# Interleaving 32x32 and 64x64 matmuls by quadrant in a five-convolution kernel

## The chip, the cores and the metric

The kernel runs on the 8 cores of one Trainium2 chip, each core with 4 of the batch's 32 images and a whole program of its own. The metric is device time in microseconds (us) of the slowest core. The profile is of one execution, on its slowest core, core 7.

## What is computed

The reference is a chain of five 3x3 convolutions with 16 channels in and out on images of 256 x 256, and a bias at the end. Cut to what matters:

```python
x = conv(posit_round(x), posit_round(W0)) + b0           # layer 0
x = conv(relu(conv(x, w1) + b1), w2) + b2 + x            # layer 1
x = conv(relu(conv(x, w1') + b1'), w2') + b2' + x        # layer 2
h = relu(nd(rows)[..., None] * W1[0] + mlp_b1)           # layer 3: nd depends on row - column alone
x = x + (einsum('qkm,mh->qkh', h, W2) + mlp_b2).transpose(2, 0, 1)
```

The inputs are float32. In the kernel the first convolution (l = 0) multiplies bf16 values, which hold the rounded numbers; the four others (l = 1 to 4) multiply float32.

## The kernel before, in words

**Tiling.** The 128 partitions hold 16 channels of 8 things: two rows of a row pair, two columns of a column pair, and two halves `p` of a core's images. So the input lanes fall into two halves of 64 partitions (`p`), each of two quarters of 32 (`quad`, the row of the pair). The outputs fall into two halves of 64 partitions of PSUM (`z`). A pair (p, z) is a quadrant of TensorE's 128 x 128 array, 64 x 64 in size, with four 32 x 32 sub-tiles.

**Products.** With rows in pairs a 3x3 convolution of one row pair takes the pair itself (all 64 lanes of a half to 64 outputs, a 64x64 matmul, here "large") and one row of a neighbouring pair (32 lanes to 32 outputs, a 32x32 matmul, "small"). Both are done for two column shifts `dx` and two bands of the image (`BANDS`; a band is the upper or lower half of an image). So a task, a chunk of 512 columns in one layer, has 2 x 2 x 4 = 16 large matmuls, four in each quadrant, and 2 x 2 x 8 = 32 small ones, eight in each quadrant, two on each of its four sub-tiles (the two bands use different sub-tiles). Each product of a band and a half accumulates in PSUM bank 2*band + p of the task's four banks. `products` (L300 to L350) issues them.

**Order of the work.** `ORDER` (L83) is the list of all 82 tasks by step s: (1, s), (3, s-2), (0, s+1), (2, s-1), (4, s-3), written (layer, chunk). Layers 0, 2 and 4 have 16 chunks, layers 1 and 3 have 17, whose last has only 193 columns. `TURN` is a task's place in that list. TensorE works through the list; its PSUM banks alternate between two halves by TURN % 2. In a task with an odd turn all 32 small matmuls come first and then the 16 large ones, with an even turn the large ones first (L340 to L349). So the size of the tile changes once in a task, and two neighbouring tasks meet with the same size. In layer 4 `bias` (L283) puts 16 matmuls of 64x32 between the two sizes.

**Waits of TensorE.** `conv` (L374) waits for the task's source and, by `wait_for_banks(l, i, 0)`, for the first band's banks to have been read out by the task two turns before; `wait_for_banks(l, i, 1)` for the second band's banks stands inside the first part, ahead of the first matmul of band 1 (L312, L325). The last matmul of a task signals `conv_done[l]`.

**The other engines.** ScalarE (ACT) reads out layers 0 and 1 and band 0 of layer 3 (L451, L463), takes sign and magnitude of the input for the rounding (L417, L418, L428) and computes the bias' hidden values (L483). VectorE (DVE) does the rest of the rounding (L546 to L571), the residual of layer 2 (L609), band 1 of layer 3 (L599) and the result (L625). GpSimd (POOL) masks edges and copies ring rows (L695 to L721). SyncE (SP) issues loads and stores.

Of the kernel before, what the change touches and what calls it, by code (L numbers as in the profile page):

```python
# [31 lines left out]
HALF, QUAD = 64, 32  # L32
BANDS = 2
# [50 lines left out]
TURN = {t: n for n, t in enumerate(ORDER)}  # L84
# [4 lines left out]
def width_of(l, i):  # L89
    return min(BANK, FLAT - BANK * i) if l % 2 else BANK  # L90


def lower_blocks(c, band):


    return min(WB, HB + 4 * (c + 1)) if band else HB - 4 * c


def flipped(l, band, after):

    aligned = (l % 2 == 0) == after
    return band if aligned else 0
# [9 lines left out]
def build_program(nc, x, w0, ws, biases, consts, mlp, scalars, out):  # L112
    with ExitStack() as ctx:
# [156 lines left out]
        @block.tensor  # L270
        def _(pe):
            def wait_for_banks(l, i, band):

                if TURN[l, i] >= 2:
                    m, j = ORDER[TURN[l, i] - 2]
                    if m == 3 and band:
                        pe.wait_ge(read_out3_band1, j + 1)
                    elif SIGNALS[m] > 1:
                        pe.wait_ge(read_out[m], SIGNALS[m] * j + SIGNALS[m] // BANDS * (band + 1))
                    elif band == 0:  # L280
                        pe.wait_ge(read_out[m], j + 1)

            def bias(c):  # L283


                put = psum[:, TURN[4, c] % 2].rearrange("p g (r w) -> p g r w", w=WB)
                for band in range(BANDS):
                    m = lower_blocks(c, band)
                    for p in range(2):
                        for quad in range(SLOTS):  # L290
                            odd = quad % 2 ^ flipped(4, band, True)
                            lanes = slice(HALF * p, HALF * (p + 1))
                            at = QUAD * quad
                            rhs = hid[lanes, c % 2, band, odd, :, 0:m]
                            if band:
                                rhs = hid[lanes, c % 2, band, odd, :, WB - m:][:, :, ::-1]
                            pe.matmul(put[at:at + QUAD, 2 * band + p, :, 0:m], wm[lanes, :], rhs,  # L297
                                      start=False, stop=False, skip_group_check=True)

            def products(l, i, src, window):  # L300

                put = psum[:, TURN[l, i] % 2]
                big_w = w[l][:, 0:BIG].rearrange("p (b d m) -> p b d m", b=BANDS, d=2)
                small_w = w[l][:, BIG:].rearrange("p (b d m) -> p b d m", b=BANDS, d=2)
                def large(begin, end):
                    for dx in range(2):
                        lo, n, cols = window(0, dx)
                        for band in range(BANDS):  # L310
                            if begin and dx == 0 and band == 1:
                                wait_for_banks(l, i, 1)  # L312
                            for p in range(2):
                                lanes = slice(HALF * p, HALF * (p + 1))
                                for z in range(2):
                                    mm = pe.matmul(put[HALF * z:HALF * (z + 1), 2 * band + p, lo:lo + n],  # L316
                                                   big_w[lanes, band, dx], cols(src, lanes, 2 * band + z),
                                                   start=begin and dx == 0, stop=end and dx == 1, skip_group_check=True)
                    return mm

                def small(begin, end):
                    for dx in range(2):
                        for band in range(BANDS):
                            if begin and dx == 0 and band == 1:
                                wait_for_banks(l, i, 1)  # L325
                            for p in range(2):
                                for z in range(2):
                                    for quad in range(2):
                                        odd = quad ^ flipped(l, band, False)
                                        to = (1 - odd) ^ flipped(l, band, True)  # L330
                                        lanes = slice(HALF * p + QUAD * quad, HALF * p + QUAD * (quad + 1))
                                        at = HALF * z + QUAD * to
                                        lo, n, cols = window(-1 if odd else 1, dx)
                                        mm = pe.matmul(put[at:at + QUAD, 2 * band + p, lo:lo + n],  # L334
                                                       small_w[lanes, band, dx], cols(src, lanes, 2 * band + z),
                                                       start=begin and dx == 0, stop=end and dx == 1,
                                                       skip_group_check=True)
                    return mm

                if TURN[l, i] % 2:  # L340
                    small(True, False)
                    if l == 4:
                        bias(i)
                    mm = large(False, True)
                else:
                    large(True, False)
                    if l == 4:
                        bias(i)
                    mm = small(False, True)  # L349
                mm.then_inc(conv_done[l], 1)  # L350

            def to_shifted(l, i):

                n = width_of(l, i)

                def window(dr, dx):
                    f0 = max(BANK * i, PITCH if dr < 0 else 0)
                    f1 = min(BANK * i + n, HB * PITCH if dr > 0 else FLAT)
                    at = (f0 + (dr + BASE_I - 1) * PITCH + dx) % FLAT_I
                    return (f0 - BANK * i, f1 - f0,  # L360
                            lambda src, lanes, slot: src[lanes, slot, at:at + f1 - f0])

                products(l, i, t[l - 1], window)

            def to_aligned(l, c, src, ring):

                def window(dr, dx):
                    at = (4 * c) % ring + dr + 1
                    m = min(4, HB - 4 * c - dr)
                    return (0, WB * m, lambda src, lanes, slot: src[lanes, slot, at:at + m, dx:dx + WB])  # L370

                products(l, c, src, window)

            def conv(l, i):  # L374
                wait_for_banks(l, i, 0)
                if l == 0:
                    pe.wait_ge(q_ready, 1 + 2 * (i + 2))
                    to_aligned(0, i, q_rows, RING_Q)
                elif l in (1, 3):
                    if l == 1 and i == 0:  # L380
                        pe.wait_ge(weights_landed, 16 * (NCONV - 1))
                        pe.wait_ge(b_out_step, 2)
                    c = min(i, CHUNKS - 1)
                    pe.wait_ge(read_out[l - 1], c + 1)
                    if i == 0:
                        pe.wait_ge(halo_done[l - 1], 1)
                    if c >= 2:
                        pe.wait_ge(doubled[l - 1], (c + 1) // 3)
                    to_shifted(l, i)
                elif l == 2:  # L390
                    pe.wait_ge(masked[1], i + 2)
                    to_aligned(2, i, t_rows[1], RING_S)
                else:
                    pe.wait_ge(hid_ready, i + 1)
                    pe.wait_ge(masked[3], i + 2)
                    to_aligned(4, i, t_rows[3], RING_S)


            pe.wait_ge(flat_ready, 1)
            pe.wait_ge(mlp_landed, 16)  # L400
            for quad in range(SLOTS):
                mm = pe.matmul(psum[QUAD * quad:QUAD * (quad + 1), 1, 0, 0:1], wm[0:HALF, :], flat[0:HALF, :],
                               start=True, stop=True, skip_group_check=True)
            mm.then_inc(flat_done, 1)
            pe.wait_ge(cleared, 1)
            for s in range(-1, LAST + 1):
                for l, i in order_of(s):
                    conv(l, i)
# [420 lines left out]
```

## Time and profile before

| | us |
|---|---|
| time, median of 2 runs | 491.03 (490.59 and 491.47) |
| span of the profiled execution, first to last instruction, core 7 | 490.2 |
| spans of the eight cores in it | 487.2 to 490.2 |
| TensorE matmul busy | 429.8 (88% of the span) |
| VectorE busy | 326.9 (67%) |
| ScalarE busy | 276.2 (56%) |
| GpSimd busy | 89.8 (18%) |

The time that belongs to the profiled execution is its span and what lies around it: the two runs stand 0.4 and 1.3 us above the span, their median 0.8 us. Engines are called PE (TensorE matmuls), PEld (its weight loads, which overlap), DVE, ACT, POOL and SP. L316 is line 316 of the kernel. In the records each float32 matmul stands as two, with two weight loads: it goes through the array in two passes. A bf16 matmul is one pass. So a float32 task has 32 large and 64 small passes. Ends of matmuls in the records are modelled; their starts are observed.

### The profile page before, as it was taken

The numbers are of one execution on the slowest core, as the hardware profiler recorded it, in microseconds if no ns is written. First come the engines' busy times: TensorE is split into PE (matmuls) and PEld (weight loads), VectorE is DVE, ScalarE is ACT, GpSimd is POOL, SyncE is SP. The second block draws the span as 40 slices with busy tenths as digits, with TensorE's granted clock in tenths as the row PEclk, the third lists the DMA queues.
The fourth block names the chain that finished last, engine by engine and source line by source line (L and its number), as shares of the span: only waits on it lengthen the run. The fifth ranks groups of instructions, "written<-read, shape, count | busy, mean of one in ns | idle before, by whom it ended". The sixth has DMA issues, their size and how long they took to land.

```text
span 490.2 us, 16716 instructions; the slowest of 8 cores (487.2 to 490.2 us)
## 1 busy us (share of the span) xinstructions
PE 429.8 (88%) x7624; PEld 164.1 (33%) x7624; DVE 326.9 (67%) x479; ACT 276.2 (56%) x434; POOL 89.8 (18%) x154
## 2 busy tenths in 40 slices
PE   0027589697999999999999999999999999999995
PEld 0002123232334433333343333343334333334451
DVE  3999939599649687686959494949686632233414
ACT  5664685869057492929485656658483626153530
POOL 0001424311160202122120115010411111021010
PEclk9999789898989999999999999999999999999998
DMA  7422211100320505050505022231402020202014
GB/s 187 165 86 88 88 44 46 44 3 1 70 106 22 156 3 174 3 173 3 174 4 147 30 66 109 51 127 40 115 3 87 3 88 3 87 3 88 35 56 172
DMA packets 15622, 36.16 MB, mean 74 GB/s; under 512 B 2240, under 2 KB 3008, under 8 KB 15552
## 3 DMA queue, kind: packets, MB, share of 16 engines
q1 hardware_dynamic: 15552, 35.10, 22.8%
q8 instruction: 60, 0.98, 0.8%
q14 instruction: 10, 0.08, 0.1%
HBM read 18.31 MB, written 16.78 MB: 72 GB/s over the span
## 4 chain that ended last, share of the span: by engine, by line
PE 61%; DVE 25%; issue 6%; ACT 6%; DMA 1%; POOL 1%; ACTq 0%; SPq 0%; DVEq 0%; POOLq 0%
PE psum L316 35%; PE psum L334 24%; DVE t L609 6%; DVE big L558 4%; DVE rnd L562 4%; DVE x_in L560 4%; DVE x_in L546 2%; ACT sgn L417 2%; ACT x_in L418 2%; PE psum L297 2%; DVE exps L549 1%; DVE dist L556 1%; DMA x_in<-in_x 1%; ACT t L463 1%; ACT t L451 1%
## 5 line engine op out<-in xcount | busy, mean ns | idle before, releaser
L316 PE MATMUL psum<-t,w 64*64 64x512 f32 (+1 forms) x2112 | 235.8, 591 | 1.8 <-DVE t L609 1.8
L334 PE MATMUL psum<-t,w 32*32 32x512 f32 (+2 forms) x4224 | 158.1, 615 | 21.5 <-ACT t L451 5.7
L463 ACT ACTIVATE t<-psum,b 128x2048 f32<-128x2048 f32 (+35 forms) x50 | 53.2, 1098 | 156.3 <-PE psum L316 84.5
L316 PEld LDWEIGHTS psum<-t,w 64*64 64x64 f32 x2112 | 77.2, 134 | 157.9 <-issue 150.0
L334 PEld LDWEIGHTS psum<-t,w 32*32 32x32 f32 x4224 | 67.8, 105 | 98.4 <-issue 68.1
L695 POOL TENSOR_SCALAR t<-t,cst 128x4 f32<-128x4 f32 (+2 forms) x100 | 46.9, 497 | 285.6 <-ACT t L463 219.5
L483 ACT ACTIVATE hid<-logs,ml,norm 128x64 f32<-128x64 f32 (+31 forms) x256 | 89.7, 447 | 5.7 <-PE psum L316 5.7
L625 DVE SCALAR_TENSOR_TENSOR o<-psum,b_out,t 128x256 f32<-128x256 f32 (+31 forms) x126 | 51.3, 479 | 29.1 <-PE psum L316 16.8
L609 DVE SCALAR_TENSOR_TENSOR t<-psum,b,t 128x512 f32<-128x512 f32 x64 | 43.6, 743 | 28.4 <-PE psum L334 14.6
L599 DVE TENSOR_SCALAR t<-psum,b 128x1024 f32<-128x1024 f32 (+17 forms) x25 | 22.2, 913 | 50.3 <-PE psum L316 27.9
L546 DVE TENSOR_SCALAR x_in<-x_in 128x1032 f32<-128x1032 f32 (+1 forms) x34 | 23.2, 683 | 39.3 <-ACT x_in L418 39.3
L417 ACT ACTIVATE sgn<-x_in 128x1032 bf16<-128x1032 f32 (+1 forms) x34 | 34.6, 1018 | 17.7 <-DVE q L568 12.7
L428 ACT ACTIVATE dist<-exps,middle 128x1032 uint16<-128x1032 uint16 (+2 forms) x35 | 38.2, 1092 | 10.1 <-DVE exps L549 10.1
L558 DVE SCALAR_TENSOR_TENSOR big<-dist,exps 128x1032 f32<-128x1032 bf16 (+2 forms) x35 | 41.2, 1177 | 1.2
L560 DVE TENSOR_TENSOR x_in<-x_in,big 128x1032 f32<-128x1032 f32 (+1 forms) x34 | 40.3, 1186 | 1.2
L562 DVE TENSOR_TENSOR rnd<-x_in,big 128x1032 bf16<-128x1032 f32 (+1 forms) x34 | 40.3, 1186 | 1.2
L316 PE MATMUL psum<-q,wq 64*64 64x512 bf16 x256 | 18.0, 398 | 20.1 <-DVE q L568 20.1
L418 ACT ACTIVATE x_in<-x_in 128x1032 f32<-128x1032 f32 (+1 forms) x34 | 34.4, 1013 | 0.0
L451 ACT ACTIVATE t<-psum,b 128x2048 f32<-128x2048 f32 x16 | 31.4, 1964 | 3.6 <-PE psum L334 1.9
L721 POOL COPY t<-t 128x2064 f32<-128x2064 f32 x10 | 19.0, 1904 | 54.6 <-DVE t L609 48.2
L549 DVE TENSOR_SCALAR exps<-x_in 128x1032 uint16<-128x1032 uint16 (+1 forms) x34 | 23.1, 679 | 1.2
L568 DVE TENSOR_TENSOR q<-rnd,sgn 128x1032 bf16<-128x1032 bf16 (+1 forms) x34 | 23.0, 676 | 1.2
(41 smaller groups left out, 108.1 us busy)
## 6 DMA issues: line engine op xcount, KB each, us to landing
out<-o SPq DMA_DIRECT2D x64, 256.0 KB, 3.4
x_in<-in_x SPq DMA_DIRECT2D x28, 516.0 KB, 5.4
x_in<-in_x SPq DMA_DIRECT2D x6, 387.0 KB, 6.9
w<-in_w SPq DMA_DIRECT2D x4, 192.0 KB, 6.9
raw<-in_w SPq DMA_DIRECT2D x1, 192.0 KB, 2.5
cst<-in_const SPq DMA_DIRECT2D x1, 130.5 KB, 5.6
scl<-in_scalars SPq DMA_DIRECT2D x1, 1.5 KB, 5.6
ml<-in_mlp SPq DMA_DIRECT2D x1, 1.5 KB, 5.6
```

What stands on the lines that cost most here:

```text
L316: mm = pe.matmul(put[HALF * z:HALF * (z + 1), 2 * band + p, lo:lo + n], big_w[lanes, band, dx], cols(src, lanes, 2 * band + z), start=begi ...
L334: mm = pe.matmul(put[at:at + QUAD, 2 * band + p, lo:lo + n], small_w[lanes, band, dx], cols(src, lanes, 2 * band + z), start=begin and dx ...
L417: act.activation(sgn[:, u % SBUFS, 0:n], src[:, 0:n], ACT.Sign).then_inc(sgn_ready, 1)
L418: act.activation(src[:, 0:n], src[:, 0:n], ACT.Abs, scale=2.0).then_inc(mag_ready, 1)
L463: a = act.activation(t[l][:, slots, PITCH + at:PITCH + at + m], banks(l, i)[:, slots, off:off + m], ACT.Relu, bias=b[:, l:l + 1])
L483: a = act.activation(hid[:, c % 2, band, odd, r, lo:lo + m], logs[:, band, at:at + 2 * m - 1:2], ACT.Relu, scale=norm[:, 3, i:i + 1], bias ...
L558: dve.scalar_tensor_tensor(g, f.bitcast(BF16), 1.0, e.bitcast(BF16), ALU.add, ALU.mult).then_inc(big_ready, 1)
L560: dve.tensor_tensor(m, m, g, ALU.add).then_inc(tot_ready, 1)
L562: dve.tensor_tensor(rnd[:, 0:n], m, g, ALU.subtract).then_inc(rnd_ready, 1)
L609: a = dve.scalar_tensor_tensor(chunk_i(2, c)[:, n], banks_by_row(2, c)[:, n], b[:, 2:3], chunk_i(0, c)[:, n], ALU.add, ALU.add)
L625: a = dve.scalar_tensor_tensor(o_rows[:, n, :, lo:hi], banks_by_row(4, c)[:, n, :, lo:hi], b_out[:, k:k + 1], chunk_i(2, c)[:, n, :, lo:hi ...
L695: a = pool.tensor_scalar(edge, edge, cst[:, keep:keep + 1], None, ALU.mult)
```

## The change

The two helpers now issue less at a time: `large` one matmul of a given quadrant (p, z), shift and band, `small` the four matmuls of a quadrant and shift (two bands, two quarters). The order no longer depends on the turn. Each task runs four rounds, `turn` 0 and 1 by `k` 0 and 1; in a round the quadrants are gone through in the order (0,0), (0,1), (1,0), (1,1), and those with p ^ z == turn take four small matmuls, the others one large one. Then `bias` comes in layer 4, and then the eight large matmuls of the second shift. The wait for the second band's banks moves to the head of the task. The numbers of matmuls, their operands and sizes stay the same.

```diff
-                def large(begin, end):
-                    for dx in range(2):
-                        lo, n, cols = window(0, dx)
-                        for band in range(BANDS):
-                            if begin and dx == 0 and band == 1:
-                                wait_for_banks(l, i, 1)
-                            for p in range(2):
...
-                if TURN[l, i] % 2:
-                    small(True, False)
-                    if l == 4:
-                        bias(i)
-                    mm = large(False, True)
-                else:
-                    large(True, False)
-                    if l == 4:
-                        bias(i)
-                    mm = small(False, True)
+                def large(p, z, dx, band, begin, end):
+                    lo, n, cols = window(0, dx)
+                    lanes = slice(HALF * p, HALF * (p + 1))
+                    return pe.matmul(put[HALF * z:HALF * (z + 1), 2 * band + p, lo:lo + n],
+                                     big_w[lanes, band, dx], cols(src, lanes, 2 * band + z),
+                                     start=begin, stop=end, skip_group_check=True)
+
+                def small(p, z, dx, begin):
+                    for band in range(BANDS):
+                        for quad in range(2):
+                            odd = quad ^ flipped(l, band, False)
+                            to = (1 - odd) ^ flipped(l, band, True)
+                            lanes = slice(HALF * p + QUAD * quad, HALF * p + QUAD * (quad + 1))
+                            at = HALF * z + QUAD * to
+                            lo, n, cols = window(-1 if odd else 1, dx)
+                            pe.matmul(put[at:at + QUAD, 2 * band + p, lo:lo + n],
+                                      small_w[lanes, band, dx], cols(src, lanes, 2 * band + z),
+                                      start=begin, stop=False, skip_group_check=True)
+
+                wait_for_banks(l, i, 1)
+                for turn in range(2):
+                    for k in range(2):
+                        for p in range(2):
+                            for z in range(2):
+
+                                if (p ^ z) == turn:
+                                    small(p, z, k, turn == 0 and k == 0)
+                                else:
+                                    large(p, z, 0, k, turn == 0, False)
+                if l == 4:
+                    bias(i)
+                for band in range(BANDS):
+                    for p in range(2):
+                        for z in range(2):
+                            mm = large(p, z, 1, band, False, True)
                 mm.then_inc(conv_done[l], 1)
```

## Rows read from the trace of the kernel before

**Rows 1.** The page: busy times, and the chain that ended last, by engine and line.

```profile
PE 429.8 (88%) x7624; PEld 164.1 (33%) x7624; DVE 326.9 (67%) x479; ACT 276.2 (56%) x434; POOL 89.8 (18%) x154
...
PE 61%; DVE 25%; issue 6%; ACT 6%; DMA 1%; POOL 1%; ACTq 0%; SPq 0%; DVEq 0%; POOLq 0%
```

**Rows 2.** Windows, four stretches: length, then busy us of each engine, granted clock.

```profile
core 7: us, PE busy (x) PEld busy (x) DVE busy (x) ACT busy (x) POOL busy (x), PEclk, DMA share, GB/s
31.00:118.00 87.00, 66.96 (x1072) 22.60 (x1072) 72.22 (x92) 59.41 (x68) 23.02 (x29) 0.90 0.16 50
118.00:170.00 52.00, 52.00 (x896) 20.22 (x897) 35.95 (x52) 24.86 (x44) 11.46 (x16) 0.94 0.27 83
170.00:379.00 209.00, 205.03 (x3720) 78.17 (x3694) 155.18 (x226) 131.70 (x208) 39.53 (x69) 1.00 0.25 77
379.00:485.00 106.00, 105.49 (x1984) 42.87 (x1966) 38.11 (x71) 42.73 (x94) 14.78 (x32) 1.00 0.15 52
```

**Rows 3.** Chain in order of time, 386 to 440: start, us, engine and line.

```profile
388.33 1.05 PE psum L297 x32
389.38 4.39 PE psum L334 x123
393.77 7.03 PE psum L316 x64
```

**Rows 4.** Timeline of weight loads, 420 to 426: start, us, instructions, idle before.

```profile
420.51 0.25 PEld L334 LDWEIGHTS psum<-t,w 32*32 32x32 f32 x32 [0.81 <-issue]
420.97 0.10 PEld L334 LDWEIGHTS psum<-t,w 32*32 32x32 f32 x1 [0.21 <-issue]
...
424.91 0.21 PEld L316 LDWEIGHTS psum<-t,w 64*64 64x64 f32 x8 [0.84 <-issue]
425.39 0.15 PEld L316 LDWEIGHTS psum<-t,w 64*64 64x64 f32 x4 [0.28 <-issue]
425.82 0.15 PEld L316 LDWEIGHTS psum<-t,w 64*64 64x64 f32 x4 [0.28 <-issue]
```

**Rows 5.** Timeline of matmuls in narrow windows at 424.96 and 431.9.

```profile
424.37 0.60 PE L334 MATMUL psum<-t,w 32*32 32x512 f32 x2
424.91 0.66 PE L316 MATMUL psum<-t,w 64*64 64x512 f32 x4
...
431.40 0.61 PE L316 MATMUL psum<-t,w 64*64 64x512 f32 x4
431.94 0.62 PE L334 MATMUL psum<-t,w 32*32 32x512 f32 x2
```

**Rows 6.** Timeline of matmuls, windows 479.55 to 479.74 and 479.79 to 479.80.

```profile
479.06 0.76 PE L334 MATMUL psum<-t,w 32*32 32x512 f32 x8
...
479.23 0.59 PE L334 MATMUL psum<-t,w 32*32 32x512 f32 x1
479.75 0.25 PE L297 MATMUL psum<-hid,wm 64*32 64x16 f32 x9
```

**Rows 7.** Timeline of matmuls around layer 0 tasks, at 168 and at 194.

```profile
168.63 0.40 PE L316 MATMUL psum<-q,wq 64*64 64x512 bf16 x4
...
168.96 0.62 PE L334 MATMUL psum<-q,wq 32*32 32x512 bf16 x23
...
194.70 1.07 PE L316 MATMUL psum<-q,wq 64*64 64x512 bf16 x16
195.63 3.67 PE L316 MATMUL psum<-t,w 64*64 64x512 f32 x32
```

**Rows 8.** Timeline of start and end: matmuls, ScalarE at 52, VectorE after 484.

```profile
31.66 1.92 PE L316 MATMUL psum<-q,wq 64*64 64x512 bf16 x16 [20.12 <-DVE q L568]
...
39.60 3.98 PE L334 MATMUL psum<-t,w 32*32 32x512 f32 x64 [5.00 <-POOL t L713]
...
52.20 1.96 ACT L451 ACTIVATE t<-psum,b 128x2048 f32<-128x2048 f32 x1
...
484.56 2.98 DVE L625 SCALAR_TENSOR_TENSOR o<-psum,b_out,t 128x16 f32<-128x16 f32 x6 [3.60 <-PE psum L316]
```

More of the change, by code:

```diff
@@ L306, in products @@
                 small_w = w[l][:, BIG:].rearrange("p (b d m) -> p b d m", b=BANDS, d=2)
-                def large(begin, end):
-                    for dx in range(2):
-                        lo, n, cols = window(0, dx)
-                        for band in range(BANDS):
-                            if begin and dx == 0 and band == 1:
-                                wait_for_banks(l, i, 1)
-                            for p in range(2):
[L314 to L338, printed above, removed]
```

## The prediction

> **What bounds the kernel now.** I read the page first. PE is busy 88% of the span, the next engine 67%, and the chain that ended last is 61% PE [rows 1]. That is an average, so I cut the span into stretches [rows 2]. From 31 to 118 us PE works 67.0 of 87 us: the start, where layers wait for each other and for the rounding on DVE. From 118 to 485 us it is busy 52.0 + 205.0 + 105.5 = 362.5 of 367 us, 99%, while DVE has 74% in 170 to 379 and 36% after it. So for three quarters of the span the time is what TensorE needs for a task, and the question is that alone.
>
> The chain in order of time shows a task's price [rows 3]. Two tasks that meet with the same size make one piece: 64 large passes take 7.03 us, 128 small passes 4.39 us. A float32 task costs (7.03 + 4.39) / 2 = 5.71 us, one of layer 4 a further 1.05 us for its 64x32 part. Inside a large piece the weight loads come in fours, one for each quadrant, 0.43 us apart (425.39 to 425.82) [rows 4]. So one pass of 512 columns holds its tile for 0.43 us, and the four quadrants run side by side: 16 passes in a row make 6.88 of the 7.03 us. The small piece holds 8 passes for each of its 16 sub-tiles, 3.44 us, but takes 4.39: nearly 1 us for two tasks is lost because 128 small instructions come no faster than 34 ns each (4.39 / 128). This is what a mixture could win: large matmuls, few and long, would cover the slow arrival of the small ones.
>
> What decides is whether matmuls of two tile sizes can be in the array together. By the code the size changes in each of the 82 tasks, and I looked at the narrowest windows that hold one. At 424.4 the last small passes start within the row that begins at 424.37; the first large ones start at 424.91, four quadrants at once [rows 5]. At 431.4 the last four large passes start, and the first small ones at 431.94 [rows 5]. Within one size the next pass would start 0.43 us later; here it is 0.54, and the loads of the new weights have not begun before either: PEld sits idle for 0.81 and 0.84 us there (420.51, 424.91) [rows 4], against 0.28 us within one size. Better still is 479: eight small passes that start between 479.06 and 479.23 run on alone [rows 6], each sub-tile falling free 0.43 us after its own start, the first by 479.49; in the window 479.55 to 479.74 nothing new starts, and then at 479.75, 0.52 us after the last small one, the 64x32 matmuls of all tiles start together [rows 6]. The new size waits for the last matmul of the old one, wherever that runs, and then some 0.09 us more (0.52 - 0.43). I take this as the rule: one size at a time in the whole array.
>
> The Trainium skill, TensorEngine Tiling (Array Packing), section Key Properties, says that changing the tiling mode, not just the tile, drains TensorE. That speaks against this change, and rows 5 and 6 agree. Counted as nine added pauses of 0.09 us it would cost 0.8 us a task, some 55 us in all. The cost that I take is far larger, as while one size runs the quadrants that have no work of that size stand empty.
>
> **The change part by part.** Nothing is removed or added: 32 large and 64 small passes remain in a float32 task. The order is new. Written out, with S for the four small matmuls of a quadrant and L for one large one, a task is: S(00), L(01) L(10), S(11) S(00), L(01) L(10), S(11), L(00), S(01) S(10), L(11) L(00), S(01) S(10), then L(11) and the eight large ones left. That is ten groups of one size. The next task begins with S again, so each group ends with a change: ten changes a task where there was one.
>
> By the rule the groups run one after the other. A short group has two passes on each of its tiles. Small: from the first pass to the second 0.46 us (420.51 to 420.97) [rows 4], from the last start to the next size 0.52 [rows 5, 6], and some 0.02 us over four starts, 0.04 over eight: 0.99 and 1.02 us. Large: 0.48 (424.91 to 425.39) [rows 4] + 0.52 = 1.00. The 64x32 part of layer 4, such a short group already there, takes 1.05 [rows 3], so the size is right. The last group has three matmuls in quadrant (1,1), six passes: 0.48 + 4 x 0.43 + 0.52 = 2.72. In sum 2 x 0.99 + 3 x 1.02 + 4 x 1.00 + 2.72 = 11.76 us in place of 5.71. The arrival of instructions, 96 x 0.034 = 3.3 us, is now well covered, but that gain is inside the 11.76.
>
> In layer 4 the bias splits the last group: 9.04 for the first nine, 1.00, 1.05, and 0.48 + 2 x 0.43 + 0.52 = 1.86, together 12.95 in place of 6.76.
>
> Layer 0 is bf16: its 16 large passes, four on each quadrant, take 0.93 us with the change of size ahead of or behind them (194.70 to 195.63) [rows 7], so a pass is some (0.93 - 0.09) / 4 = 0.21. From its last four large starts to the first small one are 0.33 (168.63 to 168.96) [rows 7], which is a short group, and ten groups with three passes in the last make 9 x 0.33 + 0.75 = 3.7 us. Before, the 32 small ones take between 0.43 (two passes on each tile) and 1.1 (32 x 0.034); I take 0.8, the middle, and 1.7 for the task.
>
> The two tasks with 193 columns shrink with their columns but for the pauses; I take 5.4 each in place of 3.5.
>
> Over all tasks, 48 whole ones of layers 1 to 3, 16 of layer 4, two short ones and 16 of layer 0: 48 x 11.76 + 16 x 12.95 + 2 x 5.4 + 16 x 3.7 = 564 + 207 + 11 + 59 = 841 us, against 274 + 108 + 7 + 27 = 416 before.
>
> The wait for the second band moves to the head of the task. Behind it on PE stands the whole task. It is for a read-out of the task two turns before, which now has 11.8 us of the task between them, where read-outs take 2 to 3 us (1.96 for L451) [rows 8]; I cost it at nothing. If that cover were gone it would be at most such a read-out.
>
> **Sum.** PE starts its first task at 31.66 [rows 8]; nothing before it changes. Tasks: 841. The first float32 task waits 5.0 us for the first chunk's read-out and halo [rows 8], and does so still; the second waits for the read-out just before it, some 2.7 by estimate (1.96 and the signals around it [rows 8]). Waits for DVE go, since DVE has 327 us of work [rows 1] in twice the time. At the start the granted clock is at the lower level, 1.2 GHz, after idle time: there 16 bf16 passes take 1.92 us where later they take 1.07 [rows 7, 8]; I take 8 us for that over the first tasks. After the last matmul 5.7 us of result and store (484.56 to 490.2) [rows 8]. 31.7 + 841 + 7.7 + 8 + 5.7 = 894 us of span. The runs' median stands 0.8 above the span of before: 895.
>
> As a test, before by the same sum: 31.7 + 416 + the idle time of PE between 31 and 485 (24.5 [rows 2]) + 5.7 = 478, and 10 more for the stretches at a clock of 0.90 and 0.94 (0.10 x 67 + 0.06 x 52): 488 of 490.2.
>
> Its own bounds: a short group of 0.94 (two bare passes and the 0.09) gives 855; one of 1.10, if the starts spread as under slow arrival, gives 950.
>
> **The rivals.** First, sizes mix after all: the pauses in the rows might belong to overlapping tiles alone, and a matmul may start on a quadrant that stands empty. Then each quadrant takes 12 passes back to back, 12 x 0.43 = 5.16 us, and every task saves 0.55. It counts where PE is full, 118 to 485, about 56 float32 tasks: 31 us, 460 us. This is the side of faster, decided by whether a large pass starts less than 0.43 us after the last small one in another quadrant. The Trainium skill, same section, has the tiles work independently, which read across sizes would be this. Against it: in rows 6 tiles that were free did not start.
>
> Second, one size at a time, but the queue lets later matmuls of the running size go past one that waits. Then the two rounds of a turn melt: small on two quadrants 4 passes, large on the others and on (0,0) 4 passes, small 4, large 8 passes: about 1.83 + 1.86 + 1.83 + 3.58 = 9.1 us a task, and 895 - 64 x 2.66 - 16 = 709. No row shows such a pass by; at each change of before only the new size is queued behind.
>
> Third, the emptier array lets the granted clock fall to its lower level for long. Passes double: about 1,640. Rows 2 have 1.00 for all of 170 to 485, but with the array full.
>
> **How the numbers follow.** One size at a time in program order: 0.82, 895, from 850 to 950. Mixing: 0.12, 460. Passing by: 0.03, 709. Low clock: 0.03, 1,640. A measurement here tells about 2% from no change, 10 us. The range 830 to 955 holds the first case, some 0.8; the others lie too far off to be taken in. Faster 0.12; within 2% 0.02 (a mixture that gains only what new waits take); slower 0.86.
>
> **What would show it.** Right: pieces of small and large passes of about 1 us each in turn, ten to a task, the first start of each 0.5 us after the last of the one before, and about 11.8 us from one `conv_done` to the next; DVE and ACT waiting mostly for PE. Wrong: a large pass that starts while small ones of another quadrant run, or fewer, longer pieces, or a granted clock well below 1.

## The result, and the profile after

The changed kernel takes 902.45 us (902.06 and 902.85), against 491.03 before: 1.837 times as long, 95% interval 1.834 to 1.841. The profiled execution's span is 900.7 us on core 0. The experiments below ran later on other chips, where the kernel before took 495 to 500 us; each is compared with it on the same chip. In all nine runs of e1_one_size (484.2 to 491.5 us) cores 0 to 3 had a lower granted clock than cores 4 to 7 and took longer, by their medians (in the profiled run core 0 has 0.907 and 485.1 us, core 7 0.951 and 467.3 us), so its time is that of the lower clock.

The page of the changed kernel, its busy times and the chain that ended last:

```profile
PE 854.7 (95%) x7624; PEld 183.1 (20%) x7624; DVE 328.0 (36%) x479; ACT 274.1 (30%) x434; POOL 77.2 (9%) x154
...
PE 94%; DVE 3%; ACT 1%; DMA 1%; issue 0%; POOL 0%; DVEq 0%; SPq 0%; ACTq 0%; POOLq 0%
```

Against [rows 1] the number of matmuls is the same, 7624, and DVE and ACT work as long as before; PE's busy time has doubled, and the chain is now PE from one end to the other. Busy time alone would not say whether that is work. The windows of the long middle, with the columns of [rows 2], say that PE had no idle time in 765 us at a granted clock of 1.00:

```profile
128.50:894.00 765.50, 765.50 (x6912) 164.51 (x6912) 249.62 (x370) 214.29 (x366) 61.22 (x121) 1.00 0.12 34
```

What fills it is seen in the timeline of the matmuls of a layer 2 task, L322 small and L310 large (start, us, passes at the end):

```profile
605.32 1.06 PE L322 MATMUL psum<-t,w 32*32 32x512 f32 x8
606.31 1.08 PE L310 MATMUL psum<-t,w 64*64 64x512 f32 x4
607.32 1.09 PE L322 MATMUL psum<-t,w 32*32 32x512 f32 x16
608.34 1.08 PE L310 MATMUL psum<-t,w 64*64 64x512 f32 x4
609.34 1.06 PE L322 MATMUL psum<-t,w 32*32 32x512 f32 x8
610.33 1.07 PE L310 MATMUL psum<-t,w 64*64 64x512 f32 x2
611.33 1.09 PE L322 MATMUL psum<-t,w 32*32 32x512 f32 x16
612.35 1.08 PE L310 MATMUL psum<-t,w 64*64 64x512 f32 x4
613.36 1.09 PE L322 MATMUL psum<-t,w 32*32 32x512 f32 x16
614.37 2.79 PE L310 MATMUL psum<-t,w 64*64 64x512 f32 x18
617.09 1.06 PE L322 MATMUL psum<-t,w 32*32 32x512 f32 x8
```

The ten groups stand in the order of the program, and with the counts that it gives them: 8 passes for one quadrant's small matmuls, 16 for two; 2 or 4 large passes; 18 in the last. The starts are what counts, since the ends of matmuls are modelled and overlap the next start by some 0.07 us. From start to start a short group takes 0.99 to 1.02 us, whether 2 passes or 16 are in it, and the last 2.72. One task: 617.09 - 605.32 = 11.77 us, where two tasks took 11.42 before [rows 3].

### The profile page after: what moved, and what is told of

The parts are those of the page before. It is cut to its first block, busy times and chain, and to the rows that moved or that the text cites. A ratio compares the mean times of both kernels' runs of the same rounds, so it can differ in the third digit from the quotient of the medians.

```text
span 900.7 us, 16734 instructions; the slowest of 8 cores (898.1 to 900.7 us)
## 1 busy us (share of the span) xinstructions
PE 854.7 (95%) x7624; PEld 183.1 (20%) x7624; DVE 328.0 (36%) x479; ACT 274.1 (30%) x434; POOL 77.2 (9%) x154
## 4 chain that ended last, share of the span: by engine, by line
PE 94%; DVE 3%; ACT 1%; DMA 1%; issue 0%; POOL 0%; DVEq 0%; SPq 0%; ACTq 0%; POOLq 0%
PE psum L310 53%; PE psum L322 40%; PE psum L297 2%; DMA x_in<-in_x 1%; DVE big L550 0%; DVE rnd L554 0%; DVE x_in L552 0%; ACT t L443 0%; DVE exps L541 0%; DVE x_in L538 0%; ACT t L455 0%; DVE o L617 0%; DVE q L560 0%; POOL t L705 0%; ACT sgn L409 0%
## 5 line engine op out<-in xcount | busy, mean ns | idle before, releaser
L310 PE MATMUL psum<-t,w 64*64 64x512 f32 (+1 forms) x2112 | 467.2, 602 | 0.0
L322 PE MATMUL psum<-t,w 32*32 32x512 f32 (+1 forms) x4224 | 354.2, 593 | 9.1 <-POOL t L705 4.4
L310 PEld LDWEIGHTS psum<-t,w 64*64 64x64 f32 x2112 | 101.3, 132 | 348.8 <-issue 348.7
L322 PEld LDWEIGHTS psum<-t,w 32*32 32x32 f32 x4224 | 55.8, 103 | 268.9 <-issue 267.0
L687 POOL TENSOR_SCALAR t<-t,cst 128x4 f32<-128x4 f32 (+2 forms) x100 | 34.7, 371 | 655.9 <-ACT t L455 481.2
L322 PE MATMUL psum<-q,wq 32*32 32x512 bf16 (+1 forms) x512 | 33.5, 398 | 20.5 <-DVE q L560 20.5
L310 PE MATMUL psum<-q,wq 64*64 64x512 bf16 x256 | 40.8, 409 | 0.0
```

Source lines behind the costliest of these rows:

```text
L310: return pe.matmul(put[HALF * z:HALF * (z + 1), 2 * band + p, lo:lo + n], big_w[lanes, band, dx], cols(src, lanes, 2 * band + z), start=be ...
L322: pe.matmul(put[at:at + QUAD, 2 * band + p, lo:lo + n], small_w[lanes, band, dx], cols(src, lanes, 2 * band + z), start=begin, stop=False, ...
L687: a = pool.tensor_scalar(edge, edge, cst[:, keep:keep + 1], None, ALU.mult)
```

## The experiments

**One size, same order (e1_one_size).** Is it the size, or the hopping between quadrants and the early wait?

```diff
-                                    small(p, z, k, turn == 0 and k == 0)
+                                    large(p, z, 1, k, turn == 0, False)
```

> The order of the changed kernel, but each group of four small matmuls of a quadrant and shift is replaced by one large 64x64 matmul of that quadrant; left out are the products with the neighbouring row pair, and the large ones of the second shift are done twice instead. Theory (one tile size at a time in the whole array): with one size nothing waits, a float32 task is 12 passes on each quadrant, 12 x 0.43 = 5.16 us in place of 11.77, and the time falls to about 450 us (440 to 475), below the kernel before. Rival A (the hopping between quadrants or the wait for both bands at the head of the task costs the time, not the size): it stays near 900 us.

Measured: 487.6 us, beside 499.99 for the kernel before. The matmuls of a stretch in its timeline, the next row being a bias part:

```profile
414.09 20.84 PE L310 MATMUL psum<-t,w 64*64 64x512 f32 x192
434.86 1.12 PE L297 MATMUL psum<-hid,wm 64*32 64x64 f32 x32
```

Here 192 passes, 48 on each quadrant, take 434.86 - 414.09 = 20.77 us, 0.433 each and 5.19 us for the twelve of a task. The order by quadrants and the wait at the head are those of the changed kernel, so neither costs it anything much: rival A falls. But the total missed its stated 440 to 475, though the task has its forecast length. The windows of core 0, the slowest, say why (columns as above; the last but two is the granted clock):

```profile
118.00:379.00 261.00, 260.50 (x2480) 93.92 (x2476) 191.09 (x278) 156.91 (x251) 57.05 (x87) 0.89 0.26 77
411.00:434.80 23.80, 23.80 (x244) 8.05 (x236) 8.30 (x15) 8.69 (x18) 1.79 (x5) 1.00 0.13 45
```

From 118 to 379 us PE was busy to 99.8% at a mean granted clock of 0.89, not 1.00; by estimate that is 0.11 x 261 = 29 us, most of what the time lies above the forecast 450. At 0.89 a task of 5.19 us takes 5.8, about what it takes before. On core 7 the same stretch has 0.96. In slices of 2.5 us both cores change between 0.81 and 1.00, core 0 oftener at 0.81; core 7 of the kernel before has one such stretch, from 136 to 150 us.

Is it the full array that lowers the clock? The runs on this chip point that way but do not settle it. The mean clock over a run, as the median of cores 4 to 7, is 0.990 in e3_four_groups (below), 0.958 in the kernel before and 0.944 here; of cores 0 to 3 it is 0.990, 0.954 and 0.902. So it falls with the filling on both, by an amount that is not separated from what sets cores 0 to 3 apart. And from 411 to 434.8 us core 0 was just as busy at 1.00. The median span of cores 0 to 3 is 484 us, 11 below the kernel before, that of cores 4 to 7 476, 20 below. So a mixture that had worked would, by estimate, have got a part of the 31 us that the prediction gave it, not all.

**Diagonal quadrants (e2_diagonal).** Does the whole array keep to one size, or only tiles that share lanes, outputs or banks?

```diff
-                for turn in range(2):
-                    for k in range(2):
-                        for p in range(2):
-                            for z in range(2):
...
+                for z in range(2):
+                    first, second = (0, z), (1, 1 - z)
+                    for turn in range(2):
+                        for k in range(2):
+                            small(*(second if turn else first), k, turn == 0 and k == 0)
+                            large(*(first if turn else second), 0, k, turn == 0, False)
```

> Each small group of a quadrant is now paired with one large matmul of the quadrant diagonal to it, which shares with it neither input lanes, output partitions nor PSUM banks: S(00) L(11) twice, S(11) L(00) twice, then the same with (01) and (10), then the eight large ones left. Same matmuls, 16 groups of one size a task in place of 10. Theory (one size at a time in the whole array): 15 short groups of 0.99 to 1.0 us and 2.72 for the last, 17.6 us a float32 task, about 1,320 us in all (1,290 to 1,350). Rival B (only tiles that share lanes, partitions or banks wait for each other): the two of a diagonal run side by side, some 8.9 us a task, about 720 us.

Measured: 1,583 us (1,573 and 1,593), 3.16 times the kernel before on that chip (3.13 to 3.19). Its timeline of matmuls and, in a fence of its own, of weight loads:

```profile
410.77 1.07 PE L310 MATMUL psum<-t,w 64*64 64x512 f32 x2
411.77 1.06 PE L322 MATMUL psum<-t,w 32*32 32x512 f32 x8
412.76 1.07 PE L310 MATMUL psum<-t,w 64*64 64x512 f32 x2
...
423.44 1.06 PE L322 MATMUL psum<-t,w 32*32 32x512 f32 x8
...
441.08 0.40 PE L322 MATMUL psum<-q,wq 32*32 32x512 bf16 x4
...
521.87 0.51 PE L322 MATMUL psum<-q,wq 32*32 32x512 bf16 x4
...
527.80 1.96 PE L310 MATMUL psum<-t,w 64*64 64x512 f32 x2
```

```profile
410.77 0.19 PEld L310 LDWEIGHTS psum<-t,w 64*64 64x64 f32 x2 [0.84 <-issue]
411.77 0.15 PEld L322 LDWEIGHTS psum<-t,w 32*32 32x32 f32 x8 [0.81 <-issue]
```

A large matmul and small ones that have nothing in common still run one after the other, 1.00 us apart, and not even the weights of the next size are loaded before: rival B falls, and the gate is over the whole array. At the full clock a task of sixteen groups is 441.08 - 423.44 = 17.64 us, the 17.6 of the sum. The time is nevertheless above the stated 1,290 to 1,350, and the windows show where:

```profile
385.50:522.00 136.50, 136.50 (x823) 27.32 (x815) 33.13 (x49) 19.73 (x29) 5.34 (x15) 1.00 0.11 32
522.00:593.00 71.00, 71.00 (x239) 10.69 (x239) 9.20 (x12) 13.25 (x23) 2.62 (x3) 0.50 0.00 0
```

At 522 the granted clock falls to its lower level, 1.2 GHz, for 71 us, though PE is never idle; the short groups then take 1.9 us (row at 527.80). Such stretches recur, and the mean clock of that core is 0.828. This is the third rival of the prediction, in a kernel emptier than the one it was written for.

**Pairs on the diagonal (e6_diagonal_pairs).** Is it the emptiness of the array or the number of changes that lowers the clock?

```diff
                         for k in range(2):
                             small(*(second if turn else first), k, turn == 0 and k == 0)
+                        for k in range(2):
                             large(*(first if turn else second), 0, k, turn == 0, False)
```

> As e2_diagonal, but the two small groups of a quadrant stand next to each other, and so do the two large matmuls: S(00) S(00) L(11) L(11) S(11) S(11) L(00) L(00), the same with (01) and (10), then the eight large ones left. Eight groups of one size a task in place of 16, but all of them but the last still on one quadrant alone. At the full granted clock a group of four passes takes 1.86 us and the last one 3.58: 16.6 us a float32 task and about 1,235 us in all. Theory D (the granted clock falls to its lower level because only a quarter of the array works at a time): it falls here too, by as much as in e2_diagonal (mean 0.83 to 0.85, a time 1.2 times that of the sum): 1,400 to 1,550 us. Rival E (it falls because of the many changes of size and their pauses, which are halved here): the clock stays near 1 and the time near 1,235 us (1,215 to 1,270).

Measured: 1,264 us (1,264.37 and 1,264.39), 2.53 times before (2.527 to 2.542). Its timeline:

```profile
622.34 1.92 PE L322 MATMUL psum<-t,w 32*32 32x512 f32 x16
624.19 1.93 PE L310 MATMUL psum<-t,w 64*64 64x512 f32 x4
...
635.31 3.65 PE L310 MATMUL psum<-t,w 64*64 64x512 f32 x20
638.89 1.92 PE L322 MATMUL psum<-t,w 32*32 32x512 f32 x16
```

A task is 638.89 - 622.34 = 16.55 us, the groups 1.85 and 3.58, as forecast, and the granted clock is 0.974 to 0.988 on the eight cores. Theory D falls: a quarter of the array in use is not enough by itself to lower the clock for long. In e2_diagonal the long low stretches of core 5, but for the last two, begin behind layer 0's bf16 groups, as at 521.87, where a change comes every 0.33 us. So rival E's forecast came true, but the rate of changes alone is not the cause either: layer 0 of the changed kernel changes every 0.33 us too, and its mean clock is 0.993 or more. There the series is ten groups, seven of them on two quadrants or more, and not sixteen with all but the last on one. Which property of those short groups it is was not separated.

**Four groups (e3_four_groups).** The same half-empty groups, but merged.

```diff
-                    for k in range(2):
...
-                                if (p ^ z) == turn:
-                                    small(p, z, k, turn == 0 and k == 0)
-                                else:
-                                    large(p, z, 0, k, turn == 0, False)
+                    for size in range(2):
+                        for k in range(2):
...
+                                    if (p ^ z) == turn and size == turn:
+                                        small(p, z, k, turn == 0 and k == 0)
+                                    elif (p ^ z) != turn and size != turn:
+                                        large(p, z, 0, k, turn == 0, False)
```

> The rounds of one turn are put together by size: S(00,11) of both shifts, then L(01,10) and L(00,11) of both bands, then S(01,10) of both shifts, then the eight large ones left; four groups of one size a task in place of 10, two of them on half of the array. Theory (a group's time is the passes of its fullest tile, 0.43 us each, and about 0.14 us for the change): 1.88 + 1.86 + 1.88 + 1.86 = 7.5 us a float32 task, about 598 us (585 to 615). If instead each change of size cost a fixed time whatever the passes, six of nine added changes gone would take 2/3 off the 411 us that the change added: 628 us.

Measured: 600.5 us (600.36 and 600.66), 1.200 times before (1.194 to 1.207). Its timeline:

```profile
404.90 1.95 PE L322 MATMUL psum<-t,w 32*32 32x512 f32 x32
406.77 1.96 PE L310 MATMUL psum<-t,w 64*64 64x512 f32 x16
408.67 1.95 PE L322 MATMUL psum<-t,w 32*32 32x512 f32 x32
410.54 1.95 PE L310 MATMUL psum<-t,w 64*64 64x512 f32 x16
412.42 1.95 PE L322 MATMUL psum<-t,w 32*32 32x512 f32 x32
```

412.42 - 404.90 = 7.52 us for the 7.5 of the sum. The pieces with 32 small passes fill half of the array and take 1.87; a change and four passes cost the same whether two or four quadrants take part. A fixed price for each change (628 us) is out.

**The wait alone (e4_wait_first).**

```diff
-                            if begin and dx == 0 and band == 1:
-                                wait_for_banks(l, i, 1)
...
+                wait_for_banks(l, i, 1)
                 if TURN[l, i] % 2:
```

> The kernel before with one part of the change alone: the wait for the second band's banks stands at the head of each task. Theory: the read-out it waits for is that of the task two turns before and is done; at most the few tasks of the start feel it: 491 us, within 5. Rival A: if that wait held each task for part of a read-out of about 2 us, 82 tasks would add up to 160 us.

Measured: 497.46 us beside 495.30, ratio 1.0033 (1.0008 to 1.0058). Moving the wait costs 1.6 us in all in the kernel before, where tasks are short; rival A falls.

**One change more in a full array (e5_small_first).**

```diff
-                if TURN[l, i] % 2:
+                if True:
                     small(True, False)
```

> The kernel before with all small matmuls ahead of all large ones in every task, whatever its turn: two changes of size a task in place of one, all quadrants full in every group. Theory: a change costs 0.09 us and the slower first pass 0.02 to 0.05; a group of 64 small passes has its first 32 ready in the queue when the size changes, so it takes about 2.04 us where half of a piece of 128 takes 2.20; a group of 32 large passes takes 3.58 where half of 64 takes 3.52. Together 5.62 for 5.71 us a task, about 5 us in all: 486 us (480 to 492). Rival C (every change of size costs as much as in the changed kernel, about 411 us over nine added changes in 82 tasks, 0.55 us each): one change more a task adds 45 us, 536.

Measured: 500.85 us beside 495.30, ratio 1.0089 (1.0057 to 1.0120), 0.9% slower, where 1% faster was forecast: a miss. Its timeline:

```profile
402.83 2.35 PE L334 MATMUL psum<-t,w 32*32 32x512 f32 x64
405.11 3.67 PE L316 MATMUL psum<-t,w 64*64 64x512 f32 x32
408.71 0.65 PE L334 MATMUL psum<-q,wq 32*32 32x384 bf16 x32
```

The large group takes 3.60, near the 3.58 of the sum. The small one takes 2.28, not 2.04: the matmuls that I took to be ready at the change do not shorten the rest as I reckoned, and the forecast gain was that alone. One change more a task costs 5.88 - 5.71 = 0.17 us; rival C's 0.55 is out. So it is not the changes that make the changed kernel slow. Nine more of them at 0.17 would be, by estimate, 1.5 of its added 6.06 us. (Over the 56 tasks that the prediction counts where PE is full, 0.17 makes 9.5 us, and the time rose by 5.5; the mean granted clock was higher too, 0.982 for 0.973 by the median of cores 4 to 7, which may be the difference.)

## Why the prediction was right

The likeliest case came true, 902 for 895, and the mechanism is shown by experiments, not only by the fit.

*One size at a time in the whole array.* It was read from places where all quadrants were about to change [rows 5, 6]; that empty quadrants stay empty was an inference. e2_diagonal shows it for tiles with nothing in common, and e1_one_size that without a change of size the same order flows. The Trainium skill, TensorEngine Tiling (Array Packing), section Key Properties, has a change of mode drain TensorE; the rows of e2_diagonal agree, 1.00 us from a group to the next in another quadrant. The Trainium skill, same section, has the tiles work independently. Within one size the trace agrees: in e1_one_size the passes of four quadrants together take 0.433 us.

*The length of a group.* Short ones were put at 0.99, 1.02 and 1.00 and the last at 2.72; the timeline has 0.99, 1.02, 1.00 to 1.01 and 2.72. For layer 4 the sum said 12.95; its first group starts at 592.34 and the next task at 605.32, 12.98 us:

```profile
592.34 1.06 PE L322 MATMUL psum<-t,w 32*32 32x512 f32 x8
...
602.39 1.12 PE L297 MATMUL psum<-hid,wm 64*32 64x128 f32 x32
603.44 1.95 PE L310 MATMUL psum<-t,w 64*64 64x512 f32 x16
...
628.86 0.40 PE L322 MATMUL psum<-q,wq 32*32 32x512 bf16 x4
...
632.64 1.06 PE L322 MATMUL psum<-t,w 32*32 32x512 f32 x8
```

Layer 0 was put at 3.7 and takes 632.64 - 628.86 = 3.78. Over all tasks, with 5.35 for each of the two short ones, that is 48 x 11.77 + 16 x 12.98 + 10.7 + 16 x 3.78 = 844 us for the 841 of the sum.

*What was a little off.* The start, in the timeline of matmuls with the idle time before them:

```profile
36.35 1.49 PE L310 MATMUL psum<-q,wq 64*64 64x512 bf16 x9
42.20 1.93 PE L322 MATMUL psum<-t,w 32*32 32x512 f32 x8 [4.37 <-POOL t L705]
...
64.66 1.93 PE L322 MATMUL psum<-t,w 32*32 32x512 f32 x8 [3.33 <-ACT t L443]
...
123.34 1.06 PE L322 MATMUL psum<-t,w 32*32 32x512 f32 x8 [1.40 <-ACT t L455]
...
125.87 1.96 PE L322 MATMUL psum<-t,w 32*32 32x512 f32 x16
```

Two waits were put at 5.0 and 2.7 and are 4.37 and 3.33; a third of 1.40 was not seen. Groups of 1.9 us in place of 1.0 show the lower clock level after each; that term was put at 8, and what remains for it, with 5.7 us after the last matmul, is 900.7 - 31.3 - 844 - 9.1 - 5.7 = 10.6. So the span is 6.7 above the forecast 894: 3 from tasks, 1.4 from the third wait, 2.6 from the clock, less 0.3 of an earlier start. The time stands 1.75 above the span, not 0.8.

*The wait at the head* was costed at nothing: e4_wait_first puts it at 1.6 us in the kernel before, at most 2.9 by its interval. *The waits for DVE go*: PE is busy for all of 128.5 to 894.

*The rivals.* Mixing did not happen, and e1_one_size suggests that its price of 460 was too low, since it took the full clock for a full array (0.89 to 0.96 there). Passing by did not happen: no group in the timeline is larger than the program makes it; e3_four_groups, which comes near to that melting by hand, takes 600. The low clock did not come in the changed kernel (0.993 to 0.996), but did in e2_diagonal.

*The slow arrival of small matmuls*, which the mixture would have covered, is real (34 ns each in [rows 3]), but covering it was worth at most 0.55 us a task, against the 6.06 that a task took longer.

## What to carry to other kernels

Before interleaving matmuls of two tile sizes, look at a place in the trace where the size already changes, and at when the first weights of the new size are loaded: if that is after the last matmul of the old size in every quadrant, the two never share the array, and each group costs the passes of its fullest tile, however few tiles it fills. Put matmuls of one size together until they fill the array, and across tasks where the order allows. Price such a change by groups times passes, not by pauses: here a task's ten groups hold 9 x 2 + 6 = 24 passes one after the other where a quadrant has 12, which at 0.43 is 5.2 us, by estimate the greater part of the 6.06 added; nine more changes in a full array would have cost some 1.5.

## What the runs showed of the hardware

The granted clock went down with a full array and with a nearly empty one. With one size on all quadrants it was 0.89 over 261 us on core 0 of e1_one_size and 0.96 on core 7; how much of that is the filling stays open. With groups on one quadrant and a change every 0.33 us it fell to 0.50 for 71 us of e2_diagonal while PE was busy all the time; longer groups on one quadrant (e6_diagonal_pairs) kept a mean of 0.974 or more. And an added change of size in a full array costs 0.17 us (e5_small_first), nearly twice the 0.09 of the pause; the slower first pass (0.46 and 0.48 us for 0.43 [rows 4]) may be a part of the rest, which was not separated.
